# A language tower: the gated weights' maxima, scales and integers done by halves over ten steps of the MLP, whose steps are all written out

**Trace summary.** How to read it: one execution, slowest core, us unless ns; L and a number is a source line. 1 busy time by engine, 2 the same in 40 slices (tenths; PEclk the granted TensorE clock), 3 DMA queues, 4 the chain that set the end, 5 groups by cost and what they waited for, 6 DMA issues and landing times.

```text
span 636.0 us, 15764 instructions
## 1 busy us (share of the span) xinstructions
PE 491.2 (77%) x5930; PEld 380.1 (60%) x5930; DVE 503.2 (79%) x1067; ACT 368.4 (58%) x565; POOL 297.4 (47%) x254
## 2 busy tenths in 40 slices
PE   0075898888888888875797799999999168783876
PEld 0054776777777777664687688898988023331433
DVE  8846887888888887674468889989998649997896
ACT  1436877777667777565435574464643258766630
POOL 2010466666666666562544446555565312210463
PEclk9997999999999999778799899999999669997797
DMA  5240000000000100000040000000000000000123
GB/s 137 57 161 18 19 24 25 21 20 17 16 16 16 49 0 3 1 19 18 1 162 19 18 34 18 26 24 16 33 2 2 1 1 0 0 0 2 59 73 132
DMA packets 17450, 19.99 MB, mean 31 GB/s; under 512 B 2389, under 2 KB 14466, under 8 KB 17410
## 3 DMA queue, kind: packets, MB, share of 16 engines
q1 hardware_dynamic: 17410, 19.46, 9.5%
HBM read 11.05 MB, written 4.21 MB: 24 GB/s over the span
## 4 chain that ended last, share of the span: by engine, by line
DVE 31%; PE 30%; issue 16%; ACT 12%; POOL 8%; DVEq 1%; DMA 1%; SPq 0%; ACTq 0%; POOLq 0%
PE bank L408 20%; DVE work L1048 6%; PE bank L689 3%; POOL rstd L1378 3%; PE bank L668 3%; DVE work L1311 3%; ACT work L807 3%; POOL work L1400 2%; DVE stats L1072 2%; POOL work L1397 2%; DVE work L1092 1%; DVE work L1065 1%; ACT work L752 1%; ACT work L835 1%; DVE pmax L1293 1%
## 5 line engine op out<-in xcount | busy, mean ns | idle before, releaser
L1378 POOL TENSOR_TENSOR rstd<-veps,mhalf 128x2 f32<-128x2 f32 x64 | 45.2, 714 | 114.6 <-DVE veps L1136 56.7
L408 PE MATMUL bank<-work,hid_w 128*128 128x256 f16 x768 | 88.3, 276 | 10.1 <-DVE work L1247 10.1
L1048 DVE SCALAR_TENSOR_TENSOR work<-work,bank 128x1024 f32<-128x1024 f32 x64 | 77.7, 1216 | 13.8 <-ACT work L733 12.8
L408 PEld LDWEIGHTS bank<-work,hid_w 128*128 128x128 f16 x768 | 75.8, 99 | 20.8 <-DVE work L1247 8.1
L835 ACT ACTIVATE work<-bank,b_c 128x256 f32<-128x256 f32 x128 | 51.8, 468 | 61.9 <-PE bank L408 61.9
L408 PE MATMUL bank<-hid_w,work 128*128 128x256 f16 x768 | 86.3, 273 | 0.0
L408 PEld LDWEIGHTS bank<-hid_w,work 128*128 128x128 f16 x768 | 75.2, 98 | 8.5
L408 PE MATMUL bank<-work,wqkv_hl 128*128 128x256 f16 x384 | 50.3, 284 | 14.7 <-DVE work L1092 14.7
L1174 DVE TENSOR_TENSOR work<-work 128x1024 f16<-128x1024 f32 x32 | 40.9, 1278 | 24.9 <-ACT work L840 24.8
L408 PEld LDWEIGHTS bank<-work,wqkv_hl 128*128 128x128 f16 x384 | 37.9, 102 | 21.9 <-DVE work L1092 16.0
L689 PE MATMUL bank<-wdT,x_all 128*128 128x256 bf16 x192 | 36.4, 332 | 17.9 <-DVE x_all L1338 10.0
(11 more groups left out here) (204 smaller groups left out, 1187.2 us busy)
## 6 DMA issues: line engine op xcount, KB each, us to landing
work<-x_all SPq DMA_DIRECT2D x16, 256.0 KB, 2.3
out_h<-x_all SPq DMA_DIRECT2D x7, 512.0 KB, 2.9
tokb<-in_x SPq DMA_DIRECT2D x16, 128.0 KB
tokb<-in_x SPq DMA_DIRECT2D x16, 122.0 KB
x_all<-in_w1T SPq DMA_DIRECT2D x1, 1024.0 KB, 5.1
x_all<-in_w2T SPq DMA_DIRECT2D x1, 1024.0 KB, 7.6
h_all<-in_wqkvT SPq DMA_DIRECT2D x1, 768.0 KB, 7.4
work<-in_w_down SPq DMA_DIRECT2D x1, 704.0 KB, 7.9
```

Source lines behind the costliest of these rows:

```text
L408: mm = pe.matmul(dst, lhs[a], rhs[b], start=first and n == 0, stop=last and n == 2)
L1048: STT(out=f, in0=f, scalar=1.0, in1=bank2[k][:, :], op0=ALU.min, op1=ALU.max).then_inc(sem(name), 1)
L1378: pool.tensor_tensor(rstd[:, (n - 1) % 2, :], veps[:, (n - 1) % 2, :], mhalf[:, :], ALU.pow).then_inc(sem(f"rstd{n}"), 1)
```

**Old kernel.**

| | before |
|---|---|
| median of 3 runs | 637.49 us (637.47 to 637.52) |
| profiled execution: time, span | 637.83 us, 636.0 us |
| busy: TensorE matmul / VectorE / ScalarE / GpSimd | 491.2 / 503.2 / 368.4 / 297.4 us |
| granted TensorE clock, mean over the span | 0.929 |
| MLP steps on the trace | about 275 to 505 us from the span's start |

**Computes.**

```python
h = tok_embedding(x)                                  # 16 sequences of 256 tokens, width 256
h = h + attention_and_mlp(_layernorm(h), ...)         # linear attention, then x @ w1.T, gelu, @ w2.T, layernorm
h = h + gated(_layernorm(h), ...)

def _weight_fake_quant(w):
    scale = jnp.max(jnp.abs(w), axis=1, keepdims=True) / QMAX
    return jnp.clip(_ste_round(w / scale), -QMAX - 1.0, QMAX) * scale
def gated(x, clip_x, clip_down, w_gate, w_up, w_down):     # w_gate, w_up: 704 x 256; w_down: 256 x 704
    xq = _act_fake_quant(x, clip_x[0])
    gate = jnp.einsum('bsh,ih->bsi', xq, _weight_fake_quant(w_gate))
    up = jnp.einsum('bsh,ih->bsi', xq, _weight_fake_quant(w_up))
    h = _act_fake_quant(jax.nn.silu(gate) * up, clip_down[0])
    return jnp.einsum('bsi,hi->bsh', h, _weight_fake_quant(w_down))
```

**Change tried.** The gated weights' preparation is cut in halves and spread over steps 4 to 13. ScalarE's scaling of the three weights moves from steps 3, 4, 5 to steps 6, 8, 10, and the reciprocals of the three weights get places of their own. The loop over steps 7 to 14 becomes eight written-out steps, with waits on constants in place of register values.

```diff
-            for t in range(2, 7):
-                hidden(t, t % 2)
-            with eng.Fori(0, 4) as r:
-                for u in range(2):
-                    hidden(r * 2 + (7 + u), (7 + u) % 2)
-            for t in range(B - 1, B + 4):
+            for t in range(2, B + 4):
                 hidden(t, t % 2)
...
-                if isinstance(t, int) and 3 <= t < 6:
-                    raw = (wg_raw, wu_raw, wd_raw)[t - 3]
-                    act.wait_ge(sem("rows_inv"), t - 2)
+                if isinstance(t, int) and t in (6, 8, 10):
+                    n = (t - 6) // 2
+                    raw = (wg_raw, wu_raw, wd_raw)[n]
+                    act.wait_ge(sem("rows_inv"), n + 1)
                     for i in range(raw.shape[1]):
-                        ins = A(raw[:, i, :], raw[:, i, :], ACT.Identity, scale=inv_w[:, i:i + 1], bias=cols[:, 6:7])
+                        at = n * IC + i
+                        ins = A(raw[:, i, :], raw[:, i, :], ACT.Identity, scale=inv_w[:, at:at + 1], bias=cols[:, 6:7])
                     ins.then_inc(sem("rows_scaled"), 1)
...
+            def row_max(raw, s, lo, hi):
+
+                link(dve.tensor_reduce(s[:, lo:hi], raw[:, lo:hi, :], AX.X, ALU.max, apply_absolute_value=True))
+
+            def row_scales(s, at):
+
+                n = s.shape[1]
                 link(TS(s[:, :], s[:, :], 1.0 / QMAX, None, ALU.mult))
-                named(dve.reciprocal(inv_w[:, 0:n], s[:, :]), "rows_inv")
+                named(dve.reciprocal(inv_w[:, at:at + n], s[:, :]), "rows_inv")
+
+            def integers(raw, q, lo, hi):
+
+                return TS(q[:, lo:hi, :], raw[:, lo:hi, :], -ROUND, QMAX, ALU.add, ALU.min)
+
+            def prepare_gated(t):
+
+                half = IC // 2
+                if t == 4:
+                    dve.wait_ge(sem("gated_in"), 7 * 16)
+                    named(dve.tensor_copy(identb[:, :], ident[:, :]), "weights_int")
+                    row_max(wg_raw, swg, 0, half)
+                if t == 5:
+                    row_max(wg_raw, swg, half, IC)
+                    row_scales(swg, 0)
+                if t == 6:
+                    row_max(wu_raw, swu, 0, half)
+                if t == 7:
+                    row_max(wu_raw, swu, half, IC)
+                    row_scales(swu, IC)
+                    dve.wait_ge(sem("rows_scaled"), 1)
+                    integers(wg_raw, wq_b, 0, half)
+                if t == 8:
+                    named(integers(wg_raw, wq_b, half, IC), "weights_int")
+                    row_max(wd_raw, swd, 0, 1)
+                if t == 9:
+                    row_max(wd_raw, swd, 1, DC)
+                    row_scales(swd, 2 * IC)
+                    dve.wait_ge(sem("rows_scaled"), 2)
+                    integers(wu_raw, wu_b, 0, half)
+                if t == 10:
+                    named(integers(wu_raw, wu_b, half, IC), "weights_int")
+                if t == 11:
+                    dve.wait_ge(sem("rows_scaled"), 3)
+                    integers(wd_raw, wd_b, 0, 1)
+                if t == 12:
+                    named(integers(wd_raw, wd_b, 1, DC), "weights_int")
+                if t == 13:
+                    for c in range(DC):
+                        ins = TS(diag[:, c, :], ident[:, :], swd[:, c:c + 1], None, ALU.mult)
+                    named(ins, "weights_int")
...
-                if isinstance(t, int) and 3 <= t < 7:
-                    gated = ((wg_raw, wq_b, swg), (wu_raw, wu_b, swu), (wd_raw, wd_b, swd))
-                    if t == 3:
-                        dve.wait_ge(sem("gated_in"), 7 * 16)
-                        named(dve.tensor_copy(identb[:, :], ident[:, :]), "weights_int")
-                    if t > 3:
-                        integers(t - 3, *gated[t - 4][0:2])
-                    if t < 6:
-                        row_scales(gated[t - 3][0], gated[t - 3][2])
-                    if t == 6:
-                        for c in range(DC):
-                            ins = TS(diag[:, c, :], ident[:, :], swd[:, c:c + 1], None, ALU.mult)
-                        named(ins, "weights_int")
+                if isinstance(t, int):
+                    prepare_gated(t)
```

More of the change, by code:

```diff
@@ L1022, in split_weight @@
                       "weights_lo")
-            def row_scales(raw, s):
-                n = raw.shape[1]
-                link(dve.tensor_reduce(s[:, :], raw, AX.X, ALU.max, apply_absolute_value=True))
+            def row_max(raw, s, lo, hi):
+                link(dve.tensor_reduce(s[:, lo:hi], raw[:, lo:hi, :], AX.X, ALU.max, apply_absolute_value=True))
+            def row_scales(s, at):
+                n = s.shape[1]
                 link(TS(s[:, :], s[:, :], 1.0 / QMAX, None, ALU.mult))
-                named(dve.reciprocal(inv_w[:, 0:n], s[:, :]), "rows_inv")
@@ L1031, in integers @@
-            def integers(n, raw, q):
-                dve.wait_ge(sem("rows_scaled"), n)
-                named(TS(q, raw, -ROUND, QMAX, ALU.add, ALU.min), "weights_int")
+                named(dve.reciprocal(inv_w[:, at:at + n], s[:, :]), "rows_inv")
[36 more added lines that the diff above has]
+                    named(ins, "weights_int")
```

**Predicted.** TensorE was taken to bound an undisturbed MLP step; of the preparation's 12.4 us, 2 us would remain, so 10.4 us off, lowered to 10.1 us for collisions: 627.4 us, 8 times in 10 between 625.3 and 630.5.

**Effect.** Change in run time: -1.5%.

The changed kernel takes 628.31 us (median; 627.08 to 628.55) against 637.48 us (median of four runs, 634.13 to 637.52): a ratio of 0.9852 (95% interval 0.9833 to 0.9872), 9.2 us less. Its profiled execution took 627.08 us with a span of 625.3 us.

What follows compares the result with a forecast made beforehand.

Steps and rivals of the forecast that it cites:

- TensorE bounds an undisturbed step: Undisturbed MLP step: matmuls all the time at the full clock, 10.92 us, with VectorE 9.90 us busy.
- the preparation costs 12.4 us: MLP stretch with the weights' preparation: five steps' matmuls take 66.99 us, where five undisturbed steps would take 54.60 us.
- ScalarE's scaling, a step after its scales are known: MLP steps: the scaling goes into the 5.2 us that ScalarE idles in a step, expected to cost nothing.
- The 2.55 us: Length given for ScalarE's scaling, which before the change follows the reciprocal directly and delays the next gelus.
- writing out the loop: MLP loop: writing it out put at nothing, since the loop's step holds no gap of TensorE.
- The strongest way to end slower: Written-out MLP steps wait for instructions, 2 us in each of eight, giving about 643 us; chance of slower 0.03.
- VectorE's late maxima and integers: Preparation before the change: VectorE, late with whole maxima and integers, holds back TensorE's operands; no separate size given.
- ScalarE's chain: Preparation before the change: scaling (2.55 us) follows the reciprocal directly and delays the next gelus.
- VectorE's pieces overflow the room in their steps: MLP steps 7, 8 and 9: carried-over VectorE work overflows by 0.8, 0.4 and 0.8 us, 2 us in all.
- GpSimd and VectorE colliding: Possible loss from the 10.4 us saving, which was lowered to 10.1 us.
- my sum comes to nothing: VectorE's overflow carried from step to step, 0.55 us left over after each full one; mainly in steps 7 to 9.
- the room that a step leaves to VectorE: MLP step: about 1.5 us fit into one step without a TensorE wait, 0.91 us a step in the long run.

**Why the prediction was right.**

**The main cause.** The preparation of the gated weights held the MLP's steps up by 12.4 us before and by 2.9 us after; that is the gain of 9.2 us. By the traces two thirds of it come from ScalarE's scaling, which no longer stands between a reciprocal and the next gelus, and one third from spreading VectorE's pieces over more steps. Two further kernels were built for the other two corners of this table, one the kernel before with the scaling moved alone (630.17 us), one the changed kernel with the scaling moved back alone (634.12 us); each number is the time of twelve MLP steps less the 131.0 us that they take undisturbed:

| | scaling at once behind the reciprocal | scaling a step later |
|---|---|---|
| VectorE's pieces in steps 3 to 6 | 12.4 us (before) | 6.4 us |
| VectorE's pieces in steps 4 to 13 | 9.4 us | 2.9 us (after) |

Along a row the later scaling saves 6.0 and 6.6 us, down a column the spreading saves 3.0 and 3.6 us (from figures before rounding): the two add up. Each number comes from one trace. By the median times the same four savings are 7.1, 5.8, 3.1 and 1.9 us, and their intervals, worked out from those of the ratios, are 1.4 to 1.9 us to either side; so three of the four stand clear of noise in the times alone, and what spreading is worth once the scaling is a step later rests on the traces. In the left column TensorE's longest wait was followed by an up projection at a lower granted clock (7.01 us before and 7.08 us with the scaling moved back, in place of 5.4), so that 1.6 and 1.7 us of what the later scaling saves are clock and not waiting. With whole maxima and integers in place of halves, spread over the same steps, the cost was 3.2 us and the time 629.15 us against 628.31 us, so halving is not what brought the gain. With the loop written out and nothing else changed the kernel took 636.95 us against 637.22 us, the same within 1.4 us, so that is not either.

**Point by point.** I said that TensorE bounds an undisturbed step at 10.92 us and that the preparation costs 12.4 us in five of them: right, and the whole sum stands on it. I said that ScalarE's scaling, a step after its scales are known, fits into ScalarE's idle time and costs nothing: right. The 2.55 us that I gave for it are five of its six instructions, those that stand in the chain; the whole is 3.06 us, and in the changed kernel ScalarE still has 2.16 us left before the next gelu, which then waits for TensorE:

```profile
361.45 3.06 ACT L849 ACTIVATE work<-work,cols,inv_w 128x256 f32<-128x256 f32 x6
366.67 0.84 ACT L830 ACTIVATE work<-bank,b_c 128x256 f32<-128x256 f32 x2 [2.16 <-PE bank L403]
```

I said that writing out the loop is worth nothing: right, by the 636.95 against 637.22 us. The strongest way to end slower that I named, written-out steps that wait 2 us each for their instructions, did not show: after the change an undisturbed step takes 10.92 us as before, and no run here shows such 2 us. The order in which I named the causes was misleading: VectorE's late maxima and integers first, ScalarE's chain second. The sizes are the other way round, about 3 and 6 us.

**The term that was mis-sized.** I forecast that of the 12.4 us all would go but 2 us, by which VectorE's pieces overflow the room in their steps, and 0.3 us for GpSimd and VectorE colliding: 10.1 us off. The preparation still costs 2.9 us, 0.6 us more than these two terms; the other 0.3 us between the 627.4 us forecast and the 628.31 us measured are the difference between the 9.5 us of the traces and the 9.2 us of the medians. The mechanism held. I let VectorE overflow at steps 7, 8 and 9, by 0.8, 0.4 and 0.8 us. TensorE's transposes, after the change, start its steps 6 to 11 at (start us, us, instruction):

```profile
358.94 0.60 PE L595 MATMUL bank<-ident,work 128*128 128x128 f32 x4
370.40 0.60 PE L595 MATMUL bank<-ident,work 128*128 128x128 f32 x4
381.31 0.60 PE L595 MATMUL bank<-ident,work 128*128 128x128 f32 x4
393.19 0.60 PE L595 MATMUL bank<-ident,work 128*128 128x128 f32 x4
404.42 0.60 PE L595 MATMUL bank<-ident,work 128*128 128x128 f32 x4
416.38 0.60 PE L595 MATMUL bank<-ident,work 128*128 128x128 f32 x4
```

VectorE's piece stands at the end of its step and delays TensorE in the next. Behind the pieces of steps 7, 8 and 9 TensorE's steps are 0.96, 0.31 and 1.04 us longer than 10.92 us, 2.3 us in place of 2.0; behind that of step 5, where my sum comes to nothing, the step is 0.54 us longer. The pieces are longer than I thought. I gave steps 4 to 9 pieces of 1.1, 1.3, 0.9, 1.8, 1.3 and 1.7 us, 8.1 us in all. In order of time on VectorE after the change (start us, us, instruction) step 5 reads:

```profile
354.67 0.94 DVE L1023 TENSOR_REDUCE swg<-work 128x3 f32<-128x768 f32 x1
355.64 0.57 DVE L1028 TENSOR_SCALAR swg<-swg 128x6 f32<-128x6 f32 x1
356.24 0.19 DVE L1029 RECIPROCAL inv_w<-swg 128x6 f32<-128x6 f32 x1
356.47 0.75 DVE L1217 BATCH_NORM_STATS2 stats<-work 128x6 f32<-128x256 f32 x2
```

From 354.67 to 356.47 it is 1.80 us, not 1.3; steps 7 and 9 have 2.27 and 2.24 us, and the six steps 10.0 us. The largest part of the excess, 1.3 of 1.9 us, is the scale operation (L1028), 0.57 to 0.63 us on 6 or 2 numbers per partition, three times, where it took 0.17 us behind a whole maximum. It ends there when an operation of GpSimd ends (last section), so this is by all signs the collision for which I had put 0.3 us. In the other direction I undersized the room that a step leaves to VectorE, which I put at 0.91 us in the long run: the piece of step 8 begins at 388.99 us, 11.99 us after that of step 7; less that piece's 2.27 us, VectorE's own step is 9.72 us, a wait of 0.51 us for GpSimd included, which leaves 1.20 us in a step of 10.92 us. What is left of the cost is the length of VectorE's program and no longer ScalarE: between 332.07 and 411.58 us its only waits in order of time are those of 0.51 us for GpSimd's `rstd` and one of 0.31 us.

**What to carry to other kernels.**

Work that is put into the slack of a pipeline has to be placed by what it waits for and by what stands behind it in its engine's program order, not only by its length: 3 us of scaling fitted into 5 us of idle ScalarE, and still cost about 2 us each time, while it waited for a value that another engine made at the end of the same step. Moving the consumer one step later, with no other change, gave 6.0 us of the 9.5 us. Where an engine's slack is about 1 us a step, it can pay to spread its extra work over more steps: ten in place of four gave 3.0 to 3.6 us here by the traces. Whether the pieces were halves or whole mattered 0.3 us: with whole ones TensorE was late by 0.77 to 1.15 us in three steps, and by 0.18 us at most in the step after each.

**What the runs showed of the hardware that I had not expected.**

VectorE's scaling of six numbers per partition took 0.17 us before the change and 0.57 us after it, where it ended together with a GpSimd operation on another tile. In step 5 after the change VectorE's scale operation starts at 355.64 us and ends at 356.21; GpSimd's add (start us, us, instruction) ends at 354.89 + 1.29 = 356.18 us:

```profile
354.89 1.29 POOL L1467 TENSOR_TENSOR work<-work,b_r 128x512 f32<-128x512 f32 x1 [0.81 <-DVE work L1295]
358.82 2.09 POOL L1403 TENSOR_TENSOR rstd<-veps,mhalf 128x2 f32<-128x2 f32 x2 [2.64 <-DVE veps L1241]
```

In step 7 the two ends are 378.54 and 378.51 us, in step 9 401.76 and 401.72 us. The half maximum beside the same add was not held up (0.94 us for half of 1.75). Before the change the whole maximum outlasted GpSimd's add, which had ended (332.58 + 1.28 = 333.86 us) when the scale operation began at 334.39 us:

```profile
332.58 1.28 POOL L1442 TENSOR_TENSOR work<-work,b_r 128x512 f32<-128x512 f32 x1 [1.55 <-DVE work L1259]
337.17 1.36 POOL L1378 TENSOR_TENSOR rstd<-veps,mhalf 128x2 f32<-128x2 f32 x2 [3.32 <-DVE veps L1205]
```

It works the other way too. GpSimd's two small powers (`rstd`) take 1.36 us in this last row, where VectorE waits for ScalarE beside them, and 2.09 us in step 6 after the change, where VectorE, no longer waiting, has begun a subtraction of two SBUF tensors in between; VectorE then waits 0.51 us for the result (the rows of VectorE after the change):

```profile
359.14 1.23 DVE L1210 TENSOR_TENSOR work<-work 128x1024 f16<-128x1024 f32 x1
360.28 0.15 DVE L1257 SCALAR_TENSOR_TENSOR nmr<-mv,rstd 128x2 f32<-128x2 f32 x1
360.94 0.16 DVE L1262 SCALAR_TENSOR_TENSOR nmr<-mv,rstd 128x2 f32<-128x2 f32 x1 [0.51 <-POOL rstd L1403]
```

GpSimd's add was held up as well in the kernel before, 1.85 us in place of 1.28, where VectorE's integers (from 346.95 us, 0.94 us) had begun first:

```profile
347.17 1.85 POOL L1442 TENSOR_TENSOR work<-work,b_r 128x512 f32<-128x512 f32 x1 [0.80 <-DVE work L1259]
```

For the powers, the changed kernel with the scaling put back behind the reciprocals is the control: they start there at 358.81 us, VectorE waits for ScalarE until 362.07 us, and they take 1.36 us:

```profile
358.81 1.36 POOL L1403 TENSOR_TENSOR rstd<-veps,mhalf 128x2 f32<-128x2 f32 x2 [2.63 <-DVE veps L1241]
```

So a part of the time that an engine saves can come back as a wait for a neighbour that it now runs beside. The Trainium skill ("SBUF — State Buffer", section "Who interferes with whom") states that VectorE and GpSimd share a pair of SBUF ports as an exclusive lock, that `tensor_scalar` can take it and a `tensor_tensor` with two SBUF inputs contends with GpSimd's reads, and that `tensor_reduce` never contends on this chip. The trace agrees in all three: 0.57 us in place of 0.17 for the scale operation, 2.09 in place of 1.36 us for the powers, and no delay of the half maximum. For the powers the control shows that VectorE's subtraction makes the difference. For the scale operation no run here took GpSimd's add away, so that it is this lock and not another cause rests on the three pairs of ends that meet within 0.04 us, and on the whole maxima, behind which the add had ended and the operation took 0.17 us.
